# A decoder layer on eight cores: the bias scratch in rows of 4T+1 numbers, and no transfer for its padding

## The edit

A scratch row becomes 4T+1 = 513 numbers: the 512 of c_s and one more column of c_s that GpSimd sets to 1e9 once. The scratch write carries the whole row. A shifted row that reads past its 513 numbers goes on into the first numbers of the next row, which VectorE's mask has already set. The transfer that filled the padding, and the waits on it, are gone.

```diff
-    ROW = 4 * T + T
+    ROW = 4 * T + 1
-        c_s = [sb(f"c_s{j}", 4 * T) for j in range(2)]
+        c_s = [sb(f"c_s{j}", ROW) for j in range(2)]
...
-            sp.wait_ge(const_pool, 1)
-            sp.dma_start(scratch[:, :].rearrange("k (t w) -> t k w", w=ROW)[:, :, 4 * T:ROW],
-                         prob_t[1][:, 0:T].unsqueeze(1).to_broadcast([P, 8, T])).then_inc(pad_w, 16)
...
-                    if g == 0 and m == 0:
-                        sp.wait_ge(pad_w, 16)
                     sp.dma_start(bias[(8 * g + m) % 3][:, :],
                                  scratch[m, T - 1:T - 1 + T * (ROW - 1)].rearrange("(t w) -> t w", w=ROW - 1)[:, 0:4 * T]
                                  ).then_inc(bias_r[m], 16)
...
-                        sp.dma_start(scratch[n, :].rearrange("(t w) -> t w", w=ROW)[:, 0:4 * T],
-                                     c_s[n % 2][:, :]).then_inc(bias_w[n], 16)
+                        if g == 0 and n == 0:
+                            sp.wait_ge(pad_set, 2)
+                        sp.dma_start(scratch[n, :].rearrange("(t w) -> t w", w=ROW), c_s[n % 2][:, :]).then_inc(bias_w[n], 16)
...
-                if k == 1:
-
-                    dve.wait_ge(pad_w, 16)
                 nc.vector.tensor_copy(prob_t[k % 2][:, :], TP[:, :]).then_inc(prob_out[kind], 1)
...
-            nc.gpsimd.memset(prob_t[1][:, 0:T], BIG).then_inc(const_pool, 1)
+            for c in c_s:
+                nc.gpsimd.memset(c[:, 4 * T:ROW], BIG).then_inc(pad_set, 1)
```

More of the change, by code:

```diff
@@ L327, in decoder_kernel @@
         ld_const, ld_br, ld_bq, ld_toep = sem("ld_const"), sem("ld_br"), sem("ld_bq"), sem("ld_toep")
-        ld_wp, ld_wo, ld_bproj, pad_w = sem("ld_wp"), sem("ld_wo"), sem("ld_bproj"), sem("pad_w")
+        ld_wp, ld_wo, ld_bproj, pad_set = sem("ld_wp"), sem("ld_wo"), sem("ld_bproj"), sem("pad_set")
         ld_w = [sem(f"ld_w{j}") for j in range(7)]
@@ L479, in _ @@
             sp.dma_start(const[:, :], consts[:, :]).then_inc(ld_const, 16)
-            sp.dma_start(c_s[0][0:R3, :], b_diag[:, :]).then_inc(ld_toep, 16)
+            sp.dma_start(c_s[0][0:R3, 0:4 * T], b_diag[:, :]).then_inc(ld_toep, 16)
             load_w(1)
@@ L860, in item @@
                     act.wait_ge(ld_toep, 16)
-                    nc.scalar.activation(toep[0:R3, :], c_s[0][0:R3, :], ACT.Copy).then_inc(const_act, 1)
+                    nc.scalar.activation(toep[0:R3, :], c_s[0][0:R3, 0:4 * T], ACT.Copy).then_inc(const_act, 1)
                     act.wait_ge(ld_const, 16)
@@ L996, in constants @@
                 dve.wait_ge(ld_const, 16)
-                nc.vector.scalar_tensor_tensor(out=toep[0:R3, :], in0=c_s[0][0:R3, :], scalar=pick[0:R3, 5:6], in1=y[0:R3, :],
+                nc.vector.scalar_tensor_tensor(out=toep[0:R3, :], in0=c_s[0][0:R3, 0:4 * T], scalar=pick[0:R3, 5:6], in1=y[0:R3, :],
                                                op0=ALU.mult, op1=ALU.add).then_inc(const_dve, 1)
@@ L1059, in item @@
                         need(dve, bias_w[n + 6], 16 * g)
-                    nc.vector.tensor_tensor(c_s[n % 2][:, :].rearrange("p (h t) -> p h t", h=4),
+                    nc.vector.tensor_tensor(c_s[n % 2][:, 0:4 * T].rearrange("p (h t) -> p h t", h=4),
                                             cmask[:, :].unsqueeze(1).to_broadcast([P, 4, T]),
@@ L1093, in item @@
                     if g == 0:
-                        dve.wait_ge(const_pool, 3)
+                        dve.wait_ge(const_pool, 2)
                     for s in range(2):
@@ L1166, in item @@
                     if g == 0:
-                        dve.wait_ge(const_pool, 2)
+                        dve.wait_ge(const_pool, 1)
                     dve.wait_ge(gate_chain, 4 * g + 2 * n + 2 * k)
@@ L1177, in item @@
                     if g == 0:
-                        dve.wait_ge(const_pool, 4)
+                        dve.wait_ge(const_pool, 3)
                     nc.vector.tensor_copy(g_t[0:GR, c], F[0:GR, c]).then_inc(gate_copied, 1)
```

## The computation

```python
R = (X @ Wr + br).reshape(b, t, h, nb).transpose(0, 2, 1, 3)     # nb = 10, h = 16
d = arange(t)[:, None] - arange(t)[None, :]
valid = (d >= 0) & (d < maxlen)
bias = where(valid, 0.0, NEG)
D_ntT = where(valid[None], b_nd[:, clip(d, 0, maxlen - 1)], 0.0)
extra = einsum('bhtn,ntp->bhtp', R, D_ntT)
logits = einsum('bhtd,bhpd->bhtp', Q, K) / sqrt(dq) + bias + extra
W = softmax(logits, axis=-1)
```

## Where the time went without the edit

| | us |
|---|---|
| median of 3 runs | 352.19 (351.92 to 354.73) |
| the profiled execution | 352.43 |
| its span on the slowest core (core 3) | 350.6 |
| spans of the 8 cores | 341.6 to 350.6 |
| TensorE busy | 322.0 (92%) |
| VectorE busy | 236.9 (68%) |
| ScalarE busy | 201.1 (57%) |
| GpSimd busy | 123.0 (35%) |
| the packets of the transfers, share of 16 DMA engines | 27.9% |

### One profiled run, no edit

How to read it: one execution, slowest core, us unless ns; L and a number is a source line. 1 busy time by engine, 2 the same in 40 slices (tenths; PEclk the granted TensorE clock), 3 DMA queues, 4 the chain that set the end, 5 groups by cost and what they waited for, 6 DMA issues and landing times.

```text
span 350.6 us, 8486 instructions; the slowest of 8 cores (341.6 to 350.6 us)
## 1 busy us (share of the span) xinstructions
PE 322.0 (92%) x2852; PEld 291.6 (83%) x2852; DVE 236.9 (68%) x978; ACT 201.1 (57%) x690; POOL 123.0 (35%) x136
## 2 busy tenths in 40 slices
PE   1599699999999999999989999999899997979994
PEld 1488589999888898899978999989798986969993
DVE  0667558756866597648856776776767869674775
ACT  0767358846686278556636796286559744671110
POOL 2025242321433235243222335443415535245232
PEclk9999989999999999999999999999999999889999
DMA  6968864756301034142100142132000000000001
GB/s 178 304 196 234 257 179 153 241 130 183 117 3 63 21 102 152 60 122 90 63 3 0 60 124 66 56 120 93 2 2 1 2 3 31 2 0 2 1 2 60
DMA packets 20055, 30.45 MB, mean 87 GB/s; under 512 B 2230, under 2 KB 9910, under 8 KB 20014
## 3 DMA queue, kind: packets, MB, share of 16 engines
q1 hardware_dynamic: 20014, 29.93, 27.9%
HBM read 19.96 MB, written 9.96 MB: 85 GB/s over the span
## 4 chain that ended last, share of the span: by engine, by line
PE 67%; DVE 8%; issue 6%; DMA 6%; ACT 4%; POOL 4%; SPq 2%; POOLq 0%; DVEq 0%; ACTq 0%
PE ps_f L565 9%; PE ps_f L566 8%; PE ps_f L567 8%; PE ps_t L795 8%; PE ps_s L780 7%; PE ps_mo L635 6%; PE ps_mo L621 5%; PE ps_av L818 4%; PE ps_av L824 3%; DMA at<-in_wq 3%; POOL prob L1353 2%; ACT prob L930 2%; PE ps_f L676 2%; PE ps_s L621 2%; DMA bias<-bias_scratch 1%
## 5 line engine op out<-in xcount | busy, mean ns | idle before, releaser
L930 ACT ACTIVATE prob<-prob,low 128x128 f32<-128x128 f32 x256 | 100.3, 393 | 70.0 <-DVE low L1243 69.4
L1353 POOL TENSOR_TENSOR prob<-prob,inv 128x512 f32<-128x512 f32 x64 | 68.0, 1063 | 142.5 <-DVE inv L1252 142.5
L1266 DVE COPY prob_t<-ps_t 128x512 f32<-128x512 f32 x64 | 44.0, 687 | 19.2 <-PE ps_t L795 17.2
L930 ACT ACTIVATION_READ_ACCUMULATOR prob<-prob,low 128x1 f32 x256 | 48.3, 189 | 0.0
L795 PE MATMUL ps_t<-const,prob 128*128 128x128 f32 x256 | 41.7, 287 | 3.8 <-POOL prob L1353 3.1
L1243 DVE CUSTOM_DVE_ANT_0 prob<-ps_s,bias 128x128 f32<-128x128 f32 x128 | 29.3, 285 | 13.9 <-PE ps_s L780 9.7
L795 PEld LDWEIGHTS ps_t<-const,prob 128*128 128x128 f32 x256 | 28.6, 143 | 11.2 <-POOL prob L1353 7.0
L1243 DVE CUSTOM_DVE_ANT_0 prob<-ps_s,const 128x128 f32<-128x128 f32 x128 | 29.5, 286 | 9.0 <-PE ps_s L780 8.8
L635 PE MATMUL ps_mo<-wp_s,at 128*128 128x256 f32 x128 | 29.3, 381 | 0.7 <-ACT at L947 0.7
L635 PEld LDWEIGHTS ps_mo<-wp_s,at 128*128 128x128 f32 x128 | 23.7, 190 | 4.1 <-ACT at L947 0.9
L1060 DVE TENSOR_TENSOR c_s<-const,ps_f 128x512 f32<-128x512 f32 x32 | 21.6, 677 | 5.8 <-PE ps_f L676 4.9
(11 more groups left out here) (192 smaller groups left out, 898.8 us busy)
## 6 DMA issues: line engine op xcount, KB each, us to landing
bias_scratch<-c_s SPq DMA_DIRECT2D x32, 256.0 KB, 2.4
bias<-bias_scratch SPq DMA_DIRECT2D x32, 256.0 KB, 3.2
raw<-in_x_t SPq DMA_DIRECT2D x4, 256.0 KB, 3.1
at<-in_wv SPq DMA_DIRECT2D x2, 512.0 KB, 5.5
wp_s<-in_wproj SPq DMA_DIRECT2D x1, 1024.0 KB, 8.5
raw<-in_ctx_t SPq DMA_DIRECT2D x4, 256.0 KB, 3.1
xn<-in_x SPq DMA_DIRECT2D x4, 256.0 KB, 3.1
x<-in_wfc_t SPq DMA_DIRECT2D x4, 256.0 KB, 3.5
```

Source lines behind the costliest of these rows:

```text
L930: nc.scalar.activation(p[:, h * T:(h + 1) * T], p[:, h * T:(h + 1) * T], ACT.Exp, bias=low[k % 2][:, h:h + 1], scale=-1.0, accum_out=total ...
L1266: nc.vector.tensor_copy(prob_t[k % 2][:, :], TP[:, :]).then_inc(prob_out[kind], 1)
L1353: nc.gpsimd.tensor_tensor(p, p, inv[k % 2][:, :].unsqueeze(2).to_broadcast([P, 4, T]), ALU.mult).then_inc(normed[kind], 1)
```

## Forecast, written ahead of the run

The prediction took TensorE, busy 92% of the span, to bound the kernel. It subtracted 0.5 us for the removed transfer, with nothing added: 352.2 - 0.5 = 351.7 us, 8 in 10 between 349.3 and 354.2.

## On the chip

The edit cost 5.7% of the run time.

The changed kernel takes 373.42 us at the median (371.23 to 385.78, 4 runs) beside 353.10 for the kernel before (351.92 to 354.73, 4 runs). In some executions of any kernel the cores of one die get a lower clock and take longer; the ratios compare executions without that. Here the ratio is 1.0572, with a 95% interval of 1.0486 to 1.0658: slower by 5.7%, some 20 us. All eight cores are longer: their spans are 356.7 to 371.7 us, where they were 341.6 to 350.6 before. The median core went from 345.5 to 362.1 us, by 16.6 us; the slowest one lost some more. The profiled execution took 373.44 us.

A forecast was written before the change was run, and what follows sets the result against it.

The forecast's parts named there:

- The gain: At the start, removing the 512 KB padding transfer frees 1.5 us of queue, at most 0.8 on the path; 0.5 counted.
- The price of the transfers: Scratch writes of 2052 bytes a row, unaligned, and contiguous reads: a few tenths more or less per transfer cost nothing later.
- The slack: Scratch writes and reads, 2.4 and 3.2 us at the median, run some slots ahead; one read on chain, at 32.90 us.
- The other side: First seven scratch writes cut or slow, 1 us more each: some 5 us, to 357 us; slower over 1%: 0.11.

## Review

### Why the prediction was wrong

The main cause is that the scratch write became slow at its new addresses. With rows of 513 numbers, each row starts 2052 bytes after the one before it, mostly not at a multiple of 32 bytes. While the queue is crowded by the weight loads, such a write of 256.5 KB lands after 8.7 us instead of 3.3 (medians of the first 60 us). VectorE then waits for it before it can reuse c_s (14.5 us in seven waits, 0.8 us before) and for the read behind it (10.9 us in three waits; before, 4.0 us in two, put down to no transfer but most likely the same wait), and TensorE, which bounds the kernel, runs dry: 220 matmuls in the first 60 us instead of 331. The same kernel with rows of 520 or 528 numbers, and nothing else changed, took 352.46 and 353.13 us, ratios of 0.9974 and 0.9997; with 513 the ratio is 1.0572. So the whole loss hangs on the row size. The waits say the same. Over the eight cores VectorE sat idle before these two steps, the reuse of c_s and the adding of a bias tile read back, for 4.4 to 8.4 us in the kernel before, 18.9 to 32.8 us in the changed one, and 3.9 to 8.7 us with rows of 520 numbers.

What in the row size does it was narrowed down:

- Not the length of 2052 bytes: writes of 2048 bytes at a step of 513 numbers were as slow (ratio 1.0641), and writes of 2052 bytes at the old step of 640 numbers were not (1.0013).
- Not the read that became one contiguous piece: alone it gave 0.9998.
- Not an unaligned start alone: all rows moved by 4 bytes at the step of 640 numbers gave 1.0050.
- Not rows that meet within a few bytes, nor starts at every multiple of 4 bytes: rows of 529 numbers have both and gave 1.0083, and 1.0118 with a gap between them.
- Not a step near 2048 bytes alone: aligned rows at exactly 2048 bytes gave 0.9987, rows of 2080 bytes 0.9974.

Of the steps that were run, slow is only the combination: rows off alignment and a step within a few bytes of 2048. Why the two together are slow is open. No run shows how the rows are dealt out to the 16 engines or to the memory's parts. A step such as 514 or 517 numbers was not tried, so it isn't known how near is too near; nor were rows at exactly 2048 bytes that all start 4 bytes off, which would tell a start that is merely unaligned from one that moves by 4 bytes from row to row. All runs used eight cores, so it is open as well whether one core alone would show the loss.

The Trainium skill, "DMA: Bandwidth & Descriptors", section "Latency and other measured facts", reports copies that slow down when rows follow each other at large powers of two, and infers, unverified, that streams in step then hit the same channel of the memory. Its steps are 512 KiB and more, far above the 2 KiB here. The runs here agree with the kind only: the slow step lies beside a power of two, but the power of two itself, 2048 bytes and aligned, cost nothing (3.5 us crowded). The same page of the Trainium skill, section "How a descriptor splits into AXI transactions", says of a piece that does not start at a multiple of 256 bytes that its first transaction starts at the multiple below, and that the bytes before the start are fetched unused and still cost time. It tells this of reads, and the runs here do not show it for the writes: rows moved by 4 bytes took 2.3 us in the quiet queue instead of 2.0, but rows of 520 numbers, most of which start off a multiple of 256 bytes as well, took 2.1.

The prediction, step by step:

- The gain: the padding transfer was said to hold the queue for 1.5 us of its own, with at most 0.8 us of that on the path, and 0.5 us was counted. Removing it and nothing harmful gave ratios of 0.9974 (0.9937 to 1.0011) and 0.9997 (0.9964 to 1.0029), with rows of 520 and 528 numbers. The half microsecond, a ratio of 0.9986, is inside both intervals and can't be told from nothing, so the runs neither confirm nor refute it. That a transfer of 512 KB with 10.1 us to landing was worth so little was right.
- The price of the transfers: "A few tenths more or less per transfer cost nothing later", so the changed writes and reads entered the sum with nothing. This is the step that failed, as a size first. The premise was a change of tenths; the change was +5.4 us for a crowded write and +5.2 for a crowded read. Where it really was some tenths to one microsecond, the sentence held: with rows of 528 numbers writes took 4.6 us crowded and 2.7 us quiet, instead of 3.3 and 2.0, and the time was the same.
- The slack: writes and reads were said to run some slots ahead of use, with only one read on the chain, at 32.90 us, in a crowd of weight loads that stays. This step failed too. The read was taken with the 5.19 us that the chain shows, but it landed 8.8 us after its issue, and VectorE was idle for another 3.80 us until then, most likely for this read: in the crowd its slack was used up before the change. The crowd stayed, and it is just what makes slow packets dear. The DMA engines were busy 0.72 of the first 60 us already. All transfers share one queue, and behind the slower scratch packets the reads took 9.9 us and the weights of the projection (the tile wp_s) 12.1 us instead of 8.5. That the later weights cost time is not shown: with aligned rows at 2048 bytes they landed after 11.1 us, and that kernel was as fast as before.
- The other side was named: rows cut in two, or written slowly, 1 us each for seven writes, 357 us; all of slower by over 1% had a chance of 0.11. Rows were not cut: the number of packets fell by about the padding's. They were written slowly. The extra time of a write was mis-sized five times over (5.4 us instead of 1), and it was stopped at seven early writes, while the loss went on past 60 us: the slowest core was 12.7 us late at 44 us of the old time, 15.3 at 85 and 21.1 at 172.

A part of the loss is likely TensorE's clock: it was granted 0.83 of full speed over the first 60 us after the change, 0.97 before, and 0.66 against 0.91 from 40 to 60 us, the stretch in which TensorE did 80 matmuls instead of 152. The lower clock goes with its waiting; how much of the loss it makes was not measured. It is not the cause by itself: with rows of 520 numbers the clock was 0.91 in the first 60 us and that kernel was as fast as the one before.

### What to carry to other kernels

When a change gives rows in device memory a new step, put the alignment of the step on the list of what is changed, beside bytes and number of transfers, and price it by a run: here 28 bytes more per row (520 numbers instead of 513) decided between 0.9974 and 1.0572. A round step costs almost nothing in bytes, and a masked column does its work in 8 or 16 copies as well as in one (rows of 520 and 528 numbers). A transfer that is hidden when the queue is free isn't hidden when the queue is nearly full: before trusting slack, look at the DMA share of the very stretch, 0.72 here, at the time from issue to landing and not only at the piece on the chain (8.8 against 5.19 us here), and ask what a doubled landing would hold up.

### What was not expected of the hardware

- Unaligned rows at a step of 2052 bytes: 8.7 us to write 256.5 KB while other loads run, against 4.7 us for unaligned rows at 2116 bytes, 3.9 us for rows of 2080 bytes and 3.5 us for aligned rows at 2048. The data are nearly the same (256 to 264.5 KB in 128 rows).
- In a quiet queue the difference is small: 3.2 us at 2052 bytes, 2.7 at 2116 and 2.0 before. Most of the price appears under load: a quiet write alone would have shown 1.2 us more, not 5.4.
- Busy DMA engines are no sign of data moved: after the change they were busy 0.79 of the first 60 us at 168 GB/s, before 0.72 at 216 GB/s.
- Writes of 513 instead of 512 numbers to the same aligned places took 2.9 and 3.0 us in the quiet part on cores 4 and 5, but 2.0 to 2.2 us on the other six. With only the read changed, cores 2 and 3 wrote in 2.8 and 2.5 us and the other six in 2.0, though the writes were those of the kernel before. Such slower pairs of cores had no visible effect on the time; why they come is open. A quiet landing read on one core alone can mislead by some 0.9 us.
